# An attention block and a top-1 expert layer in one kernel: nine tiles of the experts placed between the two passes

## The chip, the cores and the metric

One core of one Trainium2 chip. The time is the device time of one execution in microseconds (us). All times inside an execution are counted from the start of the profiled span.

## The reference, cut to what matters

The input is `H`, 16 sequences of 256 tokens with 128 features (4096 tokens), float32. Two residual blocks follow each other.

```python
x = H
x = x + attn(layernorm(x), W_qkv, b_qkv, W_proj, b_proj, gamma, beta)   # its result has the attention's input added
x = x + ffn(layernorm(x), Wr, W1, W2)

def attn(H, ...):                     # linear attention, 16 heads of 8
    q, k, v = split(H @ W_qkv.T + b_qkv); q, k = elu(q) + 1, elu(k) + 1
    kv = einsum('bhnd,bhnv->bhdv', k, v); k1 = k.sum(tokens)
    out = (q @ kv) / clip(sum(q * k1), 1e-6)
    out = out @ W_proj.T + b_proj
    return layernorm(out) * gamma + beta + H

def ffn(x, Wr, W1, W2):               # 8 experts, hidden 512; only the best expert of a token counts
    logits = x @ Wr; top_vals, top_idx = top_k(logits, 2)
    w = softmax(top_vals)[:, 0]
    return w * (gelu(x @ W1[top_idx[:, 0]]) @ W2[top_idx[:, 0]])
```

Each token goes through one expert. Which one is known only when its logits are there, so the kernel sorts the tokens by expert through DRAM.

## The kernel before, in words

**Attention pass.** The unit is a batch `b`: one sequence, two tiles of 128 tokens. A software pipeline of 26 steps (`pass_1`, L243) runs on every engine. In step `s` an engine does its part of batch `s - lag`, with lags from 1 to 6: TensorE's keys, values and queries at lag 3, the sums at 4, the projection at 5; ScalarE's squares and VectorE's `logit_a` and `rows` (the result x1) at lag 6. GpSimd computes the reciprocal standard deviations with a power (L421, L454), adds `beta` into `resid` (L444), and scatters. Each engine has its instructions in the order of the code, and waits for semaphores where it needs another engine.

**Sorting.** Batches are routed in groups of two; the last two batches are a group each (`GROUPS`, L53). VectorE finds the best expert of each token (`chosen`, L1045). TensorE turns that into ranks (`ranks`, L495) by matmuls with `seen`, the number of rows that each expert has had so far. VectorE makes the row number `pos` (L923). GpSimd then writes each tile of 128 rows into the DRAM tensor `expert_rows` with an indirect DMA (`scatter`, L397): 130 numbers a row, the token's x1, the difference of its two best logits, and its number. Each expert has a region of its own there, with 128 rows of padding ahead of it. `SCATTERS` (L273 to L278) gives one batch, two scatters, to each step from 9 on. The last of the 32 scatters belong to batches 14 and 15.

**Between the passes.** When the last group is counted (`count_ps`, L623), VectorE computes from the eight counts which rows and which expert each of the 39 tiles has: 13 small instructions (L1073 to L1092), most of them linked by a semaphore (`link`), up to `table_done`. 39 is the most that 4096 rows and 8 experts can need (32 + 7). TensorE fills its waiting time with matmuls whose result nobody reads (`keep_busy`, L628 to L633, 26 in number). SP waits for `table_done`, for the padding and for all scatters (L300 to L309), and then issues one gather of 128 rows after the other (`load_rows`, L302); from the 13th on it also waits for a buffer's count.

**Expert pass.** A pipeline of 49 steps over 39 tiles (`pass_2`, L247). For a tile: VectorE's statistics (L1118, L1123), GpSimd's power for one to three tiles at once (`TRIPLES`, L464 to L466), VectorE's `got_n` (L1114), TensorE's transpose (L640), ScalarE's copy `got_T` (L786), a copy of the expert's W1 into a fixed place by VectorE or ScalarE in turn (`load_w1`, L1097 and L765), TensorE's four hidden blocks (L646, traced as eight matmuls), ScalarE's Gelu (L782), TensorE's four result blocks (L656, eight again), VectorE's gate and residual (L1135), GpSimd's indirect store (L472). W1 and W2 of all experts are in SBUF from the start of the kernel on.

In PSUM the expert pass has two banks for each use in turn: transposes in banks 0 and 1, hidden in 2 and 3, results in 4 and 5 (L207 to L209). The counts, the ranks and the sums of the attention pass are parts of bank 4 (L197 to L199).

## Time and profile before

| | us |
|---|---|
| median of 3 runs | 195.90 |
| lowest, highest | 195.87, 196.83 |
| the profiled execution | 195.88 |
| its span | 194.2 |

| engine | busy us | share of the span |
|---|---|---|
| TensorE (PE) | 163.2 | 84% |
| TensorE weight loads (PEld) | 137.4 | 71% |
| VectorE (DVE) | 133.5 | 69% |
| GpSimd (POOL) | 130.6 | 67% |
| ScalarE (ACT) | 116.1 | 60% |

Busy time is that of instructions that compute or move data; waits are not in it. The mean granted TensorE clock is 0.962 of full speed. The shares are means over stages that differ: the attention pass ends at about 90 us, the run of expert tiles begins at about 113 us and ends at 185 us. The chain of waits gives 39% of the span to TensorE, 20% to GpSimd, 17% to issue, 8% to VectorE and 5% to DMA.

### The profile page before, as it was taken

To read this page: it belongs to the slowest core of one execution; us is meant where nothing else is said; L and a number is where in the kernel's file an instruction comes from. 1 tells how busy PE (TensorE), PEld (TensorE's weight loads), DVE (VectorE), ACT (ScalarE), POOL (GpSimd) and SP (SyncE) were. 2 spreads that over 40 slices of the span, in tenths; PEclk is the share of its full clock that TensorE was granted. 3 is DMA by queue.
4 is the path that set the end of the run, shared out by engine and by line. 5 is a ranking of instruction groups with operands and counts; after the bars stand their busy time and mean duration, and the time that the engine had idled before them with its cause. 6 is when DMAs were issued, how large, how long until landed. Compare 5 with 4: busy or idle time off the path is not lost.

```text
span 194.2 us, 4760 instructions
## 1 busy us (share of the span) xinstructions
PE 163.2 (84%) x1185; PEld 137.4 (71%) x1185; DVE 133.5 (69%) x631; ACT 116.1 (60%) x345; POOL 130.6 (67%) x184
## 2 busy tenths in 40 slices
PE   5669888999999999953069779999999999999910
PEld 2358756786787787842023579999999999999910
DVE  4788799999999999997550666667666675754200
ACT  4788887887888888532040336655656665575400
POOL 5563976479877777787870524888778677788540
PEclk9999999999999999999757999999999999999995
DMA  3999430000000110110111222333222120101100
GB/s 99 275 438 430 170 110 2 0 29 31 27 27 29 31 43 27 31 41 27 55 43 41 58 57 68 101 89 94 82 58 75 54 69 27 44 19 50 33 2 0
DMA packets 10137, 14.50 MB, mean 75 GB/s; under 512 B 2217, under 2 KB 8235, under 8 KB 9726
## 3 DMA queue, kind: packets, MB, share of 16 engines
q1 hardware_dynamic: 7328, 9.16, 14.5%
q0 software_dynamic: 2416, 4.77, 7.4%
q10 hardware_dynamic: 366, 0.27, 0.6%
q8 instruction: 11, 0.18, 0.4%
q14 instruction: 16, 0.13, 0.2%
HBM read 9.42 MB, written 5.22 MB: 75 GB/s over the span
## 4 chain that ended last, share of the span: by engine, by line
PE 39%; POOL 20%; issue 17%; DVE 8%; DMA 5%; ACT 4%; SPq 3%; POOLq 1%; ACTq 0%; DVEq 0%
PE bank L656 18%; POOL expert_rows L398 10%; PE banks_kv L646 9%; PE bank L646 8%; POOL resid L444 4%; POOL rstd L421 3%; DVE stat L878 2%; DMA x_sb<-x 2%; POOL rstd L454 2%; DMA got<-expert_rows 2%; SPq L303 1%; DMA expert_rows<-rows,pos 1%; DVE rows L984 1%; PE banks_kv L640 1%; SPq L306 1%
## 5 line engine op out<-in xcount | busy, mean ns | idle before, releaser
L472 POOL DMA_INDIRECT out<-done,got x39 | 39.8, 1021 | 12.5 <-issue 9.7
L656 PE MATMUL bank<-w_sb,hid 128*128 x312 | 41.5, 276 | 0.0
L656 PEld LDWEIGHTS bank<-w_sb,hid 128*128 128x128 f32 x312 | 37.9, 192 | 0.3
L398 POOL DMA_INDIRECT expert_rows<-rows,pos x32 | 32.1, 1004 | 8.4 <-issue 8.1
L1135 DVE SCALAR_TENSOR_TENSOR done<-bank,gate,got 128x128 f32<-128x128 f32 x39 | 13.6, 348 | 13.4 <-PE bank L656 13.4
L646 PE MATMUL banks_kv<-got_T,w_tile 128*128 128x128 f32 x160 | 21.1, 275 | 0.0
L769 ACT COPY w_tile<-w_sb 128x512 f32 x19 | 11.7, 618 | 14.3 <-DVE tile_row L1092 8.3
L646 PE MATMUL bank<-got_T,w_tile 128*128 128x128 f32 x152 | 20.1, 275 | 0.0
L646 PEld LDWEIGHTS banks_kv<-got_T,w_tile 128*128 128x128 f32 x160 | 19.4, 192 | 0.0
L782 ACT ACTIVATE hid<-banks_kv 128x512 f32<-128x512 f32 x20 | 11.9, 597 | 11.9 <-PE banks_kv L646 11.9
L613 PE MATMUL banks_proj<-wpj,attnT 128*128 128x265 f32 x64 | 18.7, 386 | 0.0
L557 PE MATMUL banks_kv<-wkv,xnT 128*128 128x264 f32 x64 | 18.7, 386 | 0.0
L646 PEld LDWEIGHTS bank<-got_T,w_tile 128*128 128x128 f32 x152 | 18.5, 192 | 0.0
L1101 DVE COPY w_tile<-w_sb 128x512 f32 x20 | 8.9, 445 | 12.3 <-PE banks_kv L646 7.8
L485 PE MATMUL bank<-ones_b 128*128 128x512 bf16 x39 | 13.1, 508 | 4.7 <-DVE tile_row L1092 2.5
L1118 DVE BATCH_NORM_STATS2 stat<-got 128x6 f32<-128x128 f32 x39 | 11.1, 285 | 7.2 <-DMA got<-expert_rows 7.0
L421 POOL TENSOR_TENSOR rstd<-var_eps,neg_half 128x2 f32<-128x2 f32 x16 | 11.5, 716 | 5.1 <-ACT squares L715 5.0
L464 POOL TENSOR_SCALAR var_eps<-moments 128x3 f32<-128x3 f32 (+2 forms) x16 | 4.0, 249 | 16.0 <-DVE moments L1123 15.7
L1114 DVE TENSOR_SCALAR got_n<-got,moments,rstd 128x128 f32<-128x128 f32 x39 | 14.2, 365 | 0.7 <-POOL rstd L466 0.6
L744 ACT ACTIVATE xn<-x_sb,nb,rstd 128x128 f32<-128x128 f32 x32 | 14.1, 489 | 1.0 <-DVE nb L866 1.0
L705 ACT ACTIVATE xx<-xn,moments,grow 128x128 f32<-128x128 f32 x32 | 13.9, 486 | 0.3 <-POOL resid L444 0.2
L466 POOL TENSOR_TENSOR rstd<-var_eps,neg_half 128x3 f32<-128x3 f32 (+2 forms) x16 | 13.0, 811 | 1.3
(170 smaller groups left out, 392.1 us busy)
## 6 DMA issues: line engine op xcount, KB each, us to landing
w_sb<-w SPq DMA_DIRECT2D x2, 2048.0 KB, 15.5
got<-expert_rows SPq DMA_DIRECT2D x39, 65.0 KB, 1.8
x_sb<-x SPq DMA_DIRECT2D x1, 1024.0 KB, 8.5
out<-done,got POOLq DMA_INDIRECT x39
expert_rows<-pad_rows POOLq DMA_DIRECT2D x1, 520.0 KB, 5.3
x_sb<-x SPq DMA_DIRECT2D x1, 512.0 KB, 6.5
expert_rows<-rows,pos POOLq DMA_INDIRECT x32, 2.4
x_sb<-x SPq DMA_DIRECT2D x2, 128.0 KB, 3.4
```

The costliest lines, as they stand in the source:

```text
L398: g.indirect_dma_start(out=rows_dram, in_=rows[:, b, t, :], out_offset=bass.IndirectOffsetOnAxis(ap=pos[:, b, t:t + 1], axis=0), in_offset ...
L421: g.tensor_tensor(rstd2[:, b6, :], var_eps2[:, b6, :], neg_half[:, 0:TB], ALU.pow)\
L472: g.indirect_dma_start(out=out, out_offset=bass.IndirectOffsetOnAxis(ap=got[:, t9, TOKEN:TOKEN + 1].bitcast(I32), axis=0), in_=done[:, t9, ...
L485: t_.matmul(out, ones_b[:, 0:P], ones_b[:, :], start=True, stop=True)
L557: mm = t_.matmul(kv_ps[t][:, 0:KVW], xnT[:, h, P * t:P * t + P], wkv[:, 0:KVW], start=False, stop=True)
L613: mm = t_.matmul(proj_ps[t][:, 0:PJW], attnT[:, h, P * t:P * t + P], wpj[:, :], start=False, stop=True)
L646: mm = t_.matmul(hid_ps[h][:, c, :], w1_tile[:, t5 % W1_SLOTS, P * c:P * c + P], got_T[:, h, :], start=True, stop=True)
L656: mm = t_.matmul(y_ps[h], hid[:, h, c, :], w2_sb[:, bass.ds(expert * HID + P * c, P)], start=c == 0, stop=c == CH - 1)
L705: i = a.activation(xx[:, b % 2, t, :], xn[:, b % 4, t, :], ACT.Identity, bias=moments1[:, b, t, 0:1], scale=grow1[:, b, t:t + 1])
L744: i = a.activation(xn[:, b1 % 4, t, :], x_tile(b1, t), ACT.Identity, bias=nb1[:, b1, t:t + 1], scale=rstd1[:, b1, t:t + 1])
L1114: v.tensor_scalar(got_n[:, t % 3, :], got[:, t, 0:D], moments3[:, t, 0:1], rstd3[:, t:t + 1], ALU.subtract, ALU.mult).then_inc(S["got_n_do ...
L1135: v.scalar_tensor_tensor(done[:, t8, :], y_ps[t8 % 2], gate[:, t8:t8 + 1], got[:, t8, 0:D], ALU.mult, ALU.add).then_inc(S["done_ready"], 1)
```

## The change

The rows of the first eight batches are counted on their own: a count matmul in step 15 and a second table on VectorE, spread over steps 15 to 18 (`early_tiles_of_experts`, `early_bounds`, `early_table`, `rows_done_early`). 2048 rows over 8 experts give at least 9 tiles that are full whatever the routing is (`EARLY`). SP gathers those nine when the scatters of batches 0 to 7 are down, and loads the W1 of each from DRAM, in sets of three. They are the first 128 rows, the second and so on of their expert's region, so they need no padding. They have tiles in SBUF, semaphores and code of their own on every engine. The other rows follow in 30 tiles, counted from the end of each region; the table subtracts the tiles already done (`n_done`). `keep_busy` between the passes goes. ScalarE loads the table of Gelu after step 20 and not after the row table. The result of a tile goes to PSUM banks 5 and 6.

The statistics of the early sets stand on VectorE in step 20, after it and after step 21; their powers on GpSimd after the first scatter of batch 12 and ahead of those of batches 14 and 15; their stores on GpSimd after the last scatter (the first three) and in steps 3 to 8 of the expert pass. The ranks of the last two groups, `select_ranks` and `number_rows` move out of the steps, and the last count stands behind `early_result(1)` on TensorE. The diff, cut to its core:

```diff
-    NT = TOK // P + E - 1
+    NT_ALL = TOK // P + E - 1
...
+    EARLY_B = 8
+    EARLY = -(-(EARLY_B * SEQ - E * (P - 1)) // P)
+    NT = NT_ALL - EARLY
+    EARLY_SETS = [(0, 3), (3, 6), (6, EARLY)]
...
-        def pass_1(step):
-            for s in range(NB + LAG + 3):
+        def pass_1(first, last, step):
+            for s in range(first, last + 1):
                 step(s, lambda lag: s - lag if 0 <= s - lag < NB else None)
...
+        EARLY_STORES_FIRST = 3
+
+        FINISH_EARLY = {0: 6, 2: 7, 3: 8}
+        POWER_AFTER = (NB - 4, 0)
...
+            sp.wait_ge(S["padding_in"], 16)
+            sp.wait_ge(S["early_table_done"], 1)
+            sp.wait_ge(S["early_scattered"], 16 * EARLY_B * TB)
+            for t in range(EARLY):
+                row = sp.value_load(early_row[t:t + 1, 0:1], min_val=0, max_val=E * REGION - P)
+                sp.dma_start(early_got[:, t, :], rows_dram[bass.ds(row, P), :]).then_inc(got_in[t], 16)
+            for t in range(EARLY):
+                expert = sp.value_load(early_expert[t:t + 1, 0:1], min_val=0, max_val=E - 1)
+                sp.dma_start(early_w1[:, t, :], w1[:, bass.ds(expert * HID, HID)]).then_inc(early_w1_in[early_set(t)], 16)
...
-            sp.wait_ge(S["padding_in"], 16)
-            sp.wait_ge(S["scattered"], 16 * NB * TB)
+            sp.wait_ge(S["early_moments_done"], len(EARLY_SETS))
+            sp.wait_ge(S["scattered"], 16 * (NB - EARLY_B) * TB)
...
             pass_2(step)
+            sp.wait_ge(S["early_stored"], 16 * EARLY)
...
-                 .then_inc(S["scattered"], 16)
+                 .then_inc(S["early_scattered" if b < EARLY_B else "scattered"], 16)
+
+            def early_power(n):
+                lo, hi = EARLY_SETS[n]
+                pool.wait_ge(S["early_eps_added"], n + 1)
+                g.tensor_tensor(early_rstd[:, lo:hi], early_var[:, lo:hi], neg_half[:, 0:hi - lo], ALU.pow)\
+                 .then_inc(S["early_rstd_done"], 1)
+
+            def early_store(t):
+                pool.wait_ge(S["early_out_ready"], t + 1)
+                pool.sem_inc(S["passed_gate"], 1)
+                g.indirect_dma_start(
+                    out=out, out_offset=bass.IndirectOffsetOnAxis(
+                        ap=early_got[:, t, TOKEN:TOKEN + 1].bitcast(I32), axis=0),
+                    in_=early_out[:, t, :], in_offset=None, bounds_check=TOK - 1, oob_is_err=False)\
+                 .then_inc(S["early_stored"], 16)
...
-                        if b >= NB - 2:
-                            pool.sem_inc(S["last_rows_leave"], 1)
+                        if b == NB - 2:
+                            early_power(1)
+                        if b == NB - 1:
+                            early_power(2)
                         for t in range(TB):
                             scatter(b, t)
+                            if (b, t) == POWER_AFTER:
+                                early_power(0)
...
-            pass_1(step)
+            pass_1(0, LAST_STEP, step)
+            for t in range(EARLY_STORES_FIRST):
+                early_store(t)
...
+                if EARLY_STORES_FIRST <= s < EARLY:
+                    early_store(s)
+                if t9 == 0:
+
+                    pool.wait_ge(S["early_stored"], 16 * EARLY)
...
+                if s == place_step(EARLY_B) + 1:
+
+                    pe.wait_ge(S["kvsum_done"], s - 3)
+                    pe.wait_ge(S["seen_done"], EARLY_GROUP + 1)
+                    t_.matmul(count_ps, ones_h[:, :], seen[:, :], start=True, stop=True)\
+                      .then_inc(S["early_count_in_ps"], 1)
...
-                if n is not None and place_step(GROUPS[n][1]) == GROUPS[n][1] + 5:
+                if n is not None and n < len(GROUPS) - 2 and place_step(GROUPS[n][1]) == GROUPS[n][1] + 5:
                     ranks(n, s)
...
+            def turn_early(t):
+                pe.wait_ge(S["early_n_done"], t + 1)
+                t_.transpose(got_ps[t % 2], early_n[:, t % 3, :], ident[:, :]).then_inc(S["early_turned"], 1)
+
+            def early_hidden(t):
+                h = t % 2
+                pe.wait_ge(S["early_T_done"], t + 1)
+                lo, hi = EARLY_SETS[early_set(t)]
+                pe.wait_ge(early_w1_in[early_set(t)], 16 * (hi - lo))
+                for c in range(CH):
+                    mm = t_.matmul(hid_ps[h][:, c, :], early_w1[:, t, P * c:P * c + P], early_T[:, h, :],
+                                   start=True, stop=True)
+                mm.then_inc(S["early_hid_in_ps"], 1)
+
+            def early_result(t):
+                h = t % 2
+                expert = pe.value_load(early_expert[t:t + 1, 0:1], min_val=0, max_val=E - 1)
+                pe.wait_ge(S["early_hid_done"], t + 1)
+                if t >= 2:
+                    pe.wait_ge(S["early_out_ready"], t - 1)
+                for c in range(CH):
+                    mm = t_.matmul(y_ps[h], early_hid[:, h, c, :], w2_sb[:, bass.ds(expert * HID + P * c, P)],
+                                   start=c == 0, stop=c == CH - 1)
+                mm.then_inc(S["early_y_in_ps"], 1)
+
+            def count_rows():
+                pe.wait_ge(S["seen_done"], len(GROUPS))
+                pe.wait_ge(S["pos_sel_done"], len(GROUPS))
+                t_.matmul(count_ps, ones_h[:, :], seen[:, :], start=True, stop=True).then_inc(S["counts_in_ps"], 1)
+
+            pass_1(0, NB + 4, step)
+
+            pe.wait_ge(S["early_table_done"], 1)
             pe.wait_ge(S["ffn_in"], 32)
-            pe.wait_ge(S["table_done"], 1)
-
-            keep_busy(BUSY_BETWEEN, bank[3][:, :])
-            for b in (1, 2):
-                pe.wait_ge(S["last_rows_leave"], b)
-                keep_busy(BUSY_BETWEEN, bank[3][:, :])
-            pe.wait_ge(S["scattered"], 16 * NB * TB)
-            keep_busy(BUSY_BEFORE_TILES, bank[3][:, :])
+            pe.wait_ge(S["phik_done"], NB)
+            pe.wait_ge(S["phiq_done"], NB)
+            pe.wait_ge(S["logit_b_done"], NB)
+            ranks(len(GROUPS) - 2, NB + 4)
+            turn_early(0)
+            turn_early(1)
+            early_hidden(0)
+            turn_early(2)
+            early_hidden(1)
+            ranks(len(GROUPS) - 1, NB + 5)
+            pe.wait_ge(S["attn_done"], NB)
+            early_result(0)
+            turn_early(3)
+            early_hidden(2)
+            pe.wait_ge(S["x1_done"], NB)
+            pe.wait_ge(S["logit_a_done"], NB)
+            early_result(1)
+            count_rows()
+            for t in range(4, EARLY + 2):
+                if t < EARLY:
+                    turn_early(t)
+                if t - 1 < EARLY:
+                    early_hidden(t - 1)
+                early_result(t - 2)
...
+            def normalise_early(t):
+                n = early_set(t)
+                act.wait_ge(S["early_nb_done"], n + 1)
+                if t >= 3:
+                    act.wait_ge(S["early_turned"], t - 2)
+                a.activation(early_n[:, t % 3, :], early_got[:, t, 0:D], ACT.Identity,
+                             bias=early_nb[:, t:t + 1], scale=early_rstd[:, t:t + 1]).then_inc(S["early_n_done"], 1)
+
+            def early_rows(t):
+                act.wait_ge(S["early_turned"], t + 1)
+                a.copy(early_T[:, t % 2, :], got_ps[t % 2]).then_inc(S["early_T_done"], 1)
+
+            def early_gelu(t):
+                act.wait_ge(S["early_hid_in_ps"], t + 1)
+                a.activation(early_hid[:, t % 2, :, :], hid_ps[t % 2], ACT.Gelu).then_inc(S["early_hid_done"], 1)
+
+            def early_tanh_of(n):
+                lo, hi = EARLY_SETS[n]
+                act.wait_ge(S["early_gap_done"], n + 1)
+                a.activation(early_tanh[:, lo:hi], early_gap[:, lo:hi], ACT.Tanh, scale=0.5)\
+                 .then_inc(S["early_tanh_done"], 1)
...
+            pass_1(0, NB + 4, step)
             act.wait_ge(S["pool_const"], 2)
             a.activation(table_taker[:, :], ident[:, 0:1], ACT.Gelu)
+            pass_1(NB + 5, LAST_STEP, step)
+            normalise_early(0)
+            normalise_early(1)
+            early_rows(0)
+            normalise_early(2)
+            early_tanh_of(0)
+            for t in range(1, EARLY + 1):
+                if t < EARLY:
+                    early_rows(t)
+                early_gelu(t - 1)
+                if t + 2 < EARLY:
+                    normalise_early(t + 2)
+                if t + 2 in (EARLY_SETS[1][0], EARLY_SETS[2][0]):
+                    early_tanh_of(1 if t + 2 == EARLY_SETS[1][0] else 2)
+                if t == EARLY - 3:
+                    act.wait_ge(S["ffn_in"], 32)
+                    act.wait_ge(S["table_done"], 1)
+                    load_w1(1)
+                    load_w1(3)
...
+            def read_early_count():
+                v.memset(early_reached[:, 0:1], 1.0)
+                dve.wait_ge(S["early_count_in_ps"], 1)
+                v.scalar_tensor_tensor(early_f[:, :], count_ps, 1.0 / P, tiles_const[:, :], ALU.mult, ALU.subtract)\
+                 .then_inc(S["early_count_read"], 1)
+
+            def early_tiles_of_experts():
+
+                dve.wait_ge(S["early_count_read"], 1)
+                chain(v.tensor_scalar(early_f[:, :], early_f[:, :], 0.5 / P - 0.5, 1.5 * WHOLE, ALU.add, ALU.add))
+                chain(v.tensor_scalar_add(early_tiles[:, :], early_f[:, :], -1.5 * WHOLE))
+                chain(v.tensor_tensor(early_m[:, :, :], early_tiles[:, :].unsqueeze(1).to_broadcast([P, E, E]),
+                                      upto[:, :, :], ALU.mult))
+                v.tensor_reduce(early_upto[:, :], early_m[:, :, :], AX.X, ALU.add).then_inc(S["early_step"], 1)
+                steps[0] += 1
...
+            def early_bounds():
+                dve.wait_ge(S["early_step"], steps[0])
+                v.tensor_scalar(early_reached[:, 1:E + 1], early_upto[:, :], tile_no[:, 0:1], None, ALU.is_le)
+                chain(v.tensor_tensor(early_before[:, :], early_upto[:, :], early_tiles[:, :], ALU.subtract))
+                v.tensor_tensor(early_mine[:, :], early_reached[:, 0:E], early_reached[:, 1:E + 1], ALU.subtract)
+                v.scalar_tensor_tensor(early_base[:, :], early_before[:, :], -float(P), first_row[:, :],
+                                       ALU.mult, ALU.add).then_inc(S["early_step"], 1)
+                steps[0] += 1
...
+            def early_table():
+                dve.wait_ge(S["early_step"], steps[0])
+                v.tensor_reduce(early_passed[:, :], early_reached[:, 1:E + 1], AX.X, ALU.add)
+                chain(v.scalar_tensor_tensor(early_sel[:, :], early_base[:, :], tile_begin[:, 0:1], early_mine[:, :],
+                                             ALU.add, ALU.mult))
+                v.tensor_scalar_min(early_expert[:, :], early_passed[:, :], float(E - 1))
+                with nc.allow_low_precision("row numbers are whole and below 2^24"):
+                    v.tensor_reduce(early_row[:, :], early_sel[:, :], AX.X, ALU.add)\
+                     .then_inc(S["early_table_done"], 1)
...
+            def early_moments_of(n):
+                lo, hi = EARLY_SETS[n]
+                for t in range(lo, hi):
+                    dve.wait_ge(got_in[t], 16)
+                    v.bn_stats(early_stat[:, t, :], early_got[:, t, 0:D]).then_inc(S["early_stats_done"], 1)
+                for t in range(lo, hi):
+                    dve.wait_ge(S["early_stats_done"], t + 1)
+                    i = v.bn_aggr(early_moments[:, t, :], early_stat[:, t, :])
+                i.then_inc(S["early_moments_done"], 1)
+                dve.wait_ge(S["early_moments_done"], n + 1)
+                v.tensor_scalar_add(early_var[:, lo:hi], early_moments[:, lo:hi, 1], LN_EPS)\
+                 .then_inc(S["early_eps_added"], 1)
+
+            def early_prepare(n):
+                lo, hi = EARLY_SETS[n]
+                dve.wait_ge(S["early_rstd_done"], n + 1)
+                v.scalar_tensor_tensor(early_nb[:, lo:hi], early_moments[:, lo:hi, 0], -1.0, early_rstd[:, lo:hi],
+                                       ALU.mult, ALU.mult).then_inc(S["early_nb_done"], 1)
+                v.tensor_tensor(early_gap[:, lo:hi], early_got[:, lo:hi, DIFF], early_rstd[:, lo:hi], ALU.mult)\
+                 .then_inc(S["early_gap_done"], 1)
...
+            def finish_early(t):
+                n = early_set(t)
+                dve.wait_ge(S["early_gate_done"], n + 1)
+                dve.wait_ge(S["early_y_in_ps"], t + 1)
+                v.scalar_tensor_tensor(early_out[:, t, :], y_ps[t % 2], early_gate[:, t:t + 1], early_got[:, t, 0:D],
+                                       ALU.mult, ALU.add).then_inc(S["early_out_ready"], 1)
...
+                if s == NB + 4:
+                    early_moments_of(0)
...
+                if s == place_step(EARLY_B) + 1:
+                    read_early_count()
...
-                    select_ranks(n)
                     difference(n)
-                    number_rows(n)
-
-            pass_1(step)
+                    if n < len(GROUPS) - 2:
+                        select_ranks(n)
+                        number_rows(n)
+                if s == place_step(EARLY_B) + 1:
+                    early_tiles_of_experts()
+                if s == place_step(EARLY_B) + 2:
+                    early_bounds()
+                if s == place_step(EARLY_B) + 3:
+                    early_table()
+                if s == place_step(EARLY_B) + 4:
+                    rows_done_early()
...
+            pass_1(0, NB + 4, step)
+            select_ranks(len(GROUPS) - 2)
+            number_rows(len(GROUPS) - 2)
+            early_prepare(0)
+            early_moments_of(1)
+            pass_1(NB + 5, NB + 5, step)
+            early_moments_of(2)
+            early_prepare(1)
+            select_ranks(len(GROUPS) - 1)
+            number_rows(len(GROUPS) - 1)
+            early_gates(0)
+            finish_early(0)
...
-            link(v.tensor_scalar_add(n_tiles[:, :], tiles_f[:, :], -WHOLE))
+            finish_early(1)
+            dve.wait_ge(S["n_done_done"], 1)
+            link(v.scalar_tensor_tensor(n_tiles[:, :], tiles_f[:, :], -WHOLE, n_done[:, :], ALU.add, ALU.subtract))
...
             load_w1(0)
+            early_prepare(2)
+            finish_early(2)
             load_w1(2)
+            early_gates(1)
+            finish_early(3)
+            finish_early(4)
+            finish_early(5)
+            early_gates(2)
...
+                if s in FINISH_EARLY:
+                    finish_early(FINISH_EARLY[s])
```

## Rows read from the trace of the kernel before

**Rows 1.** Busy time by stage: engines, PEclk, DMA share, GB/s

```profile
60.00:70.00 10.00, 9.98 (x66) 8.00 (x66) 9.24 (x39) 8.87 (x33) 7.50 (x9) 1.00 0.12 37
...
93.00:94.00 1.00, 0.00 (x0) 0.00 (x0) 0.21 (x2) 0.00 (x0) 0.81 (x3) 1.00 0.20 67
94.00:95.00 1.00, 0.00 (x0) 0.00 (x0) 0.93 (x6) 0.00 (x0) 0.99 (x1) 0.59 0.00 0
...
104.00:105.00 1.00, 1.00 (x5) 0.40 (x4) 0.00 (x0) 0.00 (x0) 0.00 (x0) 0.79 0.00 0
...
108.00:109.00 1.00, 0.28 (x1) 0.09 (x1) 0.70 (x4) 0.27 (x1) 0.71 (x2) 1.00 0.28 67
...
130.00:140.00 10.00, 10.00 (x92) 10.00 (x92) 6.62 (x29) 6.08 (x15) 7.97 (x10) 1.00 0.29 81
```

**Rows 2.** Timeline of TensorE around the gap, 86 to 120 us

```profile
90.58 0.17 PE L511 MATMUL bank<-chosen,before 128*128 128x16 f16 x1
...
98.84 8.52 PE L485 MATMUL bank<-ones_b 128*128 128x512 bf16 x26 [2.48 <-DVE tile_row L1092]
...
113.65 1.06 PE L646 MATMUL banks_kv<-got_T,w_tile 128*128 128x128 f32 x8
```

**Rows 3.** The chain of waits: start us, us, what

```profile
100.39 2.63 DMA expert_rows<-rows,pos
103.10 0.46 SPq L303
...
121.74 0.89 PE banks_kv L646 x8
...
178.62 0.89 PE banks_kv L646 x8
...
183.19 1.94 PE bank L656 x16
```

**Rows 4.** Timeline of SP's queue, 103 to 120 us

```profile
104.04 16.23 SPq L306 DMA_DIRECT2D got<-expert_rows  x15
```

**Rows 5.** Timeline of GpSimd, 86 to 120 us

```profile
92.03 0.97 POOL L398 DMA_INDIRECT expert_rows<-rows,pos  x1 [0.30 <-issue]
...
93.95 1.04 POOL L398 DMA_INDIRECT expert_rows<-rows,pos  x1 [0.19 <-issue]
...
119.27 0.88 POOL L466 TENSOR_TENSOR rstd<-var_eps,neg_half 128x3 f32<-128x3 f32 x1
```

**Rows 6.** Timeline of VectorE, 60 to 120 us

```profile
70.84 0.17 DVE L979 TENSOR_TENSOR logit_a<-banks_proj,rstd 128x16 f32<-128x16 f32 x1 [0.31 <-POOL rstd L421]
...
78.36 0.60 DVE L956 TENSOR_TENSOR attn<-bank,rden 128x256 f32<-128x256 f32 x1
...
96.40 0.17 DVE L1076 SCALAR_TENSOR_TENSOR tiles_f<-bank,tiles_const 128x8 f32<-128x8 f32 x1
...
98.54 0.15 DVE L1092 TENSOR_REDUCE tile_row<-row_sel 128x1 int32<-128x8 f32 x1
99.73 0.60 DVE L1101 COPY w_tile<-w_sb 128x512 f32 x1 [1.04 <-issue]
...
105.91 0.29 DVE L1118 BATCH_NORM_STATS2 stat<-got 128x6 f32<-128x128 f32 x1 [4.64 <-DMA got<-expert_rows]
```

**Rows 7.** DMA issues by line: KB each, us to landing

```profile
got<-expert_rows SPq DMA_DIRECT2D x39, 65.0 KB, 1.8
...
x_sb<-x SPq DMA_DIRECT2D x1, 256.0 KB, 4.6
```

**Rows 8.** Timeline of ScalarE, 70 to 120 us

```profile
72.93 0.88 ACT L744 ACTIVATE xn<-x_sb,nb,rstd 128x128 f32<-128x128 f32 x2
...
99.63 1.26 ACT L769 COPY w_tile<-w_sb 128x512 f32 x2 [8.28 <-DVE tile_row L1092]
100.92 1.28 ACT L775 ACT_TABLE_LOAD   x1
...
111.44 0.60 ACT L782 ACTIVATE hid<-bank 128x512 f32<-128x512 f32 x1 [0.26 <-PE bank L646]
```

84 lines of the change are left out of this document (71 added, 13 removed).

## The prediction

> **What bounds the kernel now.** I read the busy shares by stage first, then the chain of waits, then the timelines of the engines between 86 and 120 us. The shares [rows 1] show three stages. In the attention pass TensorE is busy 9.98 of 10 us, VectorE 9.24 and GpSimd 7.50: all three are near their limit. In the expert pass TensorE is busy 10.00 of 10 and nothing else is over 8: it alone is the bound. Between them TensorE does little: its last matmul of the attention pass proper starts at 90.58 us and the unbroken run of the expert pass begins at 113.65 [rows 2], 23 us in which its useful work is a few rank and count matmuls and two tiles.
>
> The chain of waits [rows 3] says what sets both ends. The late end: the hidden matmuls of a tile start at 121.74, and fifteen pairs of tiles later at 178.62, so a tile costs 56.88 / 30 = 1.896 us, 39 of them in all; the last matmul ends at 185.13 (183.19 + 1.94). The early end: the last scatter leaves at 100.39 and is down 2.63 us later, SP reads its first row number at 103.10, and only then do the gathers leave [rows 3, 4]. The scatters are a GpSimd queue: from 87 us on one follows another, 92.03, 93.95 and on, with one rstd power between [rows 5]. So two things can bring the end forward: fewer tiles behind the last scatter, or an earlier last scatter. The change does the first and makes the second worse.
>
> **The change part by part.** The sum is made against the profiled execution: 195.88 us, span 194.2; the median of the runs is 195.90, so nothing has to be carried over.
>
> *Nine tiles leave the expert pass.* 9 x 1.896 = **-17.1 us** [rows 3], if the stretch from the first late tiles to the end stays bound by TensorE. It does: what each late tile asks of each engine is the same. The 26 matmuls that kept TensorE busy go too; TensorE waited for other things there, so they cost nothing themselves.
>
> *VectorE's second row table inside the attention pass.* Steps 15 to 18 get 17 small instructions, some linked by a semaphore. The table of before is 13 of the same kind and takes 96.40 to 98.69, 2.29 us [rows 6], so I price them at 2.4 us. Per step VectorE idles 0.31 us before logit_a [rows 6], four times 1.2 in all. Exposed: 2.4 - 1.2 = **1.2 us** shift of all that follows. Bounds: 0 (GpSimd and TensorE have slack against VectorE that takes up all of it) and 2.4 (none of the idle time is recovered). I take the middle, as both rows point to it. TensorE's count matmul, one of the 0.17 us kind, is hidden beside the others.
>
> *SP.* The early table is ready at the end of step 17, where step 18 starts at 78.36 before [rows 6]; with the shift, 79.6. The scatters of batch 7 leave in step 16 and are down before that. Then SP issues 9 gathers and 9 weight loads, each with a value load, where before it stood in one wait. Its pitch is 16.23 / 14, less the last issue, 1.13 us [rows 4], and the first leaves 0.94 after the wait ends (103.10 to 104.04). Gathers: 80.7 to 89.8. Weights: 90.8, 91.9, 93.0 for the first set, whose landing TensorE waits for as one. A 65 KB gather lands in 1.8 us; a 256 KB load of x took 4.6 in heavy traffic [rows 7]. Bounds 1.8 and 4.6; I take 2.8, nearer the gather, since the stretch before TensorE's gap moves only 67 GB/s [rows 1]. First set down: **95.8**. Second 99.2, third 102.6, both before they are used.
>
> *GpSimd.* Three rstd powers of three columns go between the last scatters. Scatter to scatter with a power between is 93.95 - 92.03 = 1.92 us, and without one 0.97 + 0.30 of issue = 1.27, so 0.65 each for a power of two columns; one of three columns alone takes 0.88 [rows 5], which makes it some 0.8. 3 x 0.8 = **2.4 us** on the queue. They wait for VectorE's early statistics (eps at about 91, 95.4 and 99.3), each before the queue gets there (93, 98.4, 101.8). Last scatter: 100.39 + 1.2 + 2.4 = 104.0, down at 106.7; first late gather at 107.8, against 104.04 before.
>
> *Early tiles on the other engines.* Statistics of one set: three of 0.29 [rows 6], their aggregates and the links, 1.4 us of VectorE. The first set stands in step 20 and holds up x1 of batch 14, so the last projection ends at 92.8 and not 90.6; rstd of batch 15 waits in GpSimd's queue until 95.1 anyway, so this costs nothing. ScalarE's Gelu table load (1.28 us [rows 8]) moves to before the last squares and ends at 91.9, under that same cover. First rstd 93.8, first two normalisations (0.44 each, half of the 0.88 pair [rows 8]) 94.1 to 95.0, transpose, copy: ready at 95.3, before the weights.
>
> *TensorE from 95.8 on.* Hidden(0) and hidden(1), 0.9 each, to 97.6. The last ranks wait for chosen (97.5), 97.8. Result(0) to 98.8. Transpose(3) needs the second set's rstd: power at 98.4 to 99.3, VectorE 99.4, ScalarE 100.0, so 100.3. Hidden(2), result(1): 102.2, and only then the count: **102.4**. The table takes 2.3 us and has finish(1), 0.35, in it: 105.1. That is before the scatters are down (106.7), so the late count costs nothing, with 1.6 us to spare.
> Meanwhile hidden(3) to result(3): 106.2. Transpose(6) needs early_prepare(2), which on VectorE stands behind the table and the first w1 copy. The copy starts 1.04 us after the table and takes 0.60 [rows 6]: nb at 106.9, TensorE resumes at 107.9 (1.7 us lost). ScalarE's two w1 copies (1.26 us [rows 8] plus 0.5 to 0.9 for the value load) stand ahead of copy(7): another 1.1 us lost. Result(8) ends at **117.5**: 7 tiles x 1.896 = 13.3, lost 1.8 after what overlaps.
> *The join.* VectorE is at the late tile 0 when finish(5) is done, 112.1; from first statistics (105.91 [rows 6]) to the unbroken run (113.65) took 7.74 before, which gives 119.9. By TensorE: result(8) 117.5, transposes, copy 0.27, two hidden, Gelu 0.60 [rows 8], result(0), transpose(3): the hidden matmuls of late tile 2 start at **121.1**. I take the later.
>
> *Sum.* 121.1 - 113.65 = +7.45; -17.1; together -9.6. 195.9 - 9.6 = **186.3 us**. Its own range is 184 to 188.5.
>
> **The clock, against a rule.** The row: after 3.5 us without a matmul the granted clock fell from 1.00 at 93 us (2.4 GHz) to 0.59 and then 0.50 (1.2 GHz), and the run of 26 filler matmuls from 98.84 on [rows 2] brought it back: 0.79 in the stretch from 104 to 105, so at about 104.4 [rows 1]. At 108 to 109, with TensorE busy only 0.28, it stayed 1.00 [rows 1]. In the changed kernel the longest gap is 93.1 to 94.7, so I count no fall in the sum. The Trainium skill (TensorE: Matmul & The Clock Gate, "HAM oscillation — how this bites in real kernels") describes a kernel whose short bursts of matmuls, with waits for loads between, fall back to half clock at every wait; that speaks against this change, which trades an unbroken filler for bursts. By the row the sum has 0 for it, by that rule up to the 12.4 us of the last rival below.
>
> **The rivals.**
> *Clock dips once (13%).* The clock falls at about 94 us as before, and the first tiles run at half. For: before it fell at 94, and TensorE is idle half of 91 to 95 still. Against: the gap is broken. Hidden(0), hidden(1), result(0), hidden(2), result(1) take 0.9 more each until it is back 5.6 us later (98.84 to 104.4); count at 103.5 to 105, table up to 107.6, late start up to 2.5 later: **188.3**.
> *Refill at the join (10%).* VectorE blocks in finish(7) and finish(8) inside steps 2 and 3, so the late pipeline starts to fill only when result(8) is out. For: the waits are in VectorE's order. Against: the first two late normalisations stand ahead of them. 7.74 us of fill from 117.9 gives 125.6, 4.5 later: **190.8**.
> *Everything packs (10%).* No shift in the attention pass, no stalls between early tiles: 102.4 + 13.3 = 115.7, late run 1.8 earlier, and 1.2 more: **183.0**.
> *It does not do what it says (3%).* The first weights come so late that early tiles run after the last gathers: 39 tiles behind the same point, **196**.
> *Slower: half clock for all nine tiles (4%).* The matmuls never come dense enough to bring the clock back. From 95.8, nine tiles at 3.79 us end at 129.9 and not 117.5: 186.3 + 12.4 = **198.7**. For: gaps at 98.8, 106.2 and 111.9. Against: at half clock TensorE would be busy nearly without a gap, and that is what brought the clock back at 104. The early stretch holds 21.7 us with 17.1 of work in it, so 4.6 of slack; the gain of 9.6 is used up when 14.2 / 1.896 = 7.5 tiles run at half clock.
>
> **How the numbers follow.** Forecast 60%, the rivals as given. The range takes the forecast, the packed case, the dip and the refill case and leaves out the last two and the edges: **182.5 to 191**. A measurement of this kernel can tell about 0.5% from no change, 1 us. Faster by over that: 60 + 13 + 10 + 10 = 93%. Same: the 3% of the fourth. Slower: 4%.
>
> **What would show each step.** Right: 30 tiles in the unbroken run at 1.896; SP's gathers from about 80 and weights from about 91; first early hidden matmul near 96; GpSimd's last scatter near 104 with three powers in its queue; the count matmul near 102 and the table before the last landing; two gaps on TensorE behind w1 copies; result(8) near 117.5; granted clock 1.00 throughout. Wrong: the attention pass shifted by over 2.4 us; a clock of 0.50 past 100 us; over 2 us of TensorE idle between result(8) and the late run, waiting for VectorE; GpSimd waiting for early statistics, which would push the last scatter past 105; or late tiles at more than 1.9 us each, where early stores fill GpSimd's queue.

## The result, and the profile after

| | before | after |
|---|---|---|
| median, us | 196.12 (195.87 to 196.83, 4 runs) | 190.22 (189.62 to 190.50, 4 runs) |
| the profiled execution, its span | 195.88, 194.2 | 189.62, 187.8 |
| ratio, 95% interval | | 0.970 (0.968 to 0.971) |

Faster by 3%, and inside the range, but 3.9 us above the forecast of 186.3. In a later series on another chip the same kernel took 188.70 us (187.87 to 189.02, 5 runs), 0.960 (0.957 to 0.963) of the kernel before; that run, after_again, is the one that the experiments are compared with. The ratios, here and below, leave out the runs in the chip's slower state, so they can differ from the quotient of the medians in the third digit.

The rows of the prediction's own steps first. The shares by stage of the kernel after (columns: stretch, its length, busy us of TensorE, its weight loads, VectorE, ScalarE and GpSimd with the number of instructions, granted clock, DMA share, GB/s):

```profile
60.00:70.00 10.00, 9.98 (x67) 7.94 (x66) 9.23 (x41) 8.77 (x30) 7.89 (x10) 1.00 0.11 35
92.00:93.00 1.00, 1.00 (x3) 0.67 (x4) 0.86 (x7) 0.38 (x2) 0.87 (x1) 0.50 0.87 197
101.00:102.00 1.00, 1.00 (x9) 0.94 (x8) 0.45 (x4) 0.52 (x2) 0.94 (x1) 0.50 0.86 234
102.00:103.00 1.00, 1.00 (x10) 1.00 (x10) 0.01 (x1) 0.46 (x2) 0.86 (x1) 0.90 0.91 344
130.00:140.00 10.00, 8.76 (x77) 8.38 (x76) 5.52 (x25) 5.62 (x13) 6.31 (x8) 1.00 0.22 59
140.00:150.00 10.00, 10.00 (x90) 10.00 (x91) 7.03 (x31) 5.76 (x15) 8.53 (x10) 1.00 0.30 81
```

Against [rows 1] the attention pass is as full as it was. The clock is not: it is at half (1.2 GHz) from 92 to about 102 us, while TensorE is busy. And the expert pass, 10.00 busy of 10 before in 130 to 140, has 8.76 here; from 140 on it is full again.

SP's queue and the start of the chain's third part:

```profile
80.90 9.26 SPq L363 DMA_DIRECT2D early_got<-expert_rows  x9
90.95 9.64 SPq L366 DMA_DIRECT2D early_w<-w  x9
108.15 1.51 SPq L374 DMA_DIRECT2D got<-expert_rows  x2
```

```profile
93.57 3.78 DMA early_w<-w
...
127.79 3.63 DMA out<-early_out,early_got
```

Nine gathers leave from 80.90, nine weight loads from 90.95, the first late gather at 108.15 (104.04 before, [rows 4]). The third weight load takes 3.78 us to land, at 97.35. TensorE's timeline (start, duration, line and operation; in brackets the idle time before it and what ended it):

```profile
90.03 0.44 PE L686 MATMUL bank<-ident,regrouped 128*128 128x128 f32 x2 [2.05 <-DVE regrouped L1242]
92.00 0.38 PE L720 MATMUL banks_proj<-bias,ones_b 128*128 128x265 bf16 x1 [1.53 <-DVE rows L1258]
...
97.48 2.04 PE L738 MATMUL banks_kv<-early_T,early_w 128*128 128x128 f32 x8 [1.12 <-DMA early_w<-w]
...
104.64 0.17 PE L756 MATMUL bank<-seen,ones_h 128*128 128x8 f16 x1
...
109.53 0.33 PE L730 MATMUL bank<-ident,early_n 128*128 128x128 f32 x1 [0.88 <-ACT early_n L926]
...
117.28 1.15 PE L749 MATMUL bank<-w_sb,early_hid 128*128 x8
...
121.93 1.06 PE L798 MATMUL banks_kv<-got_T,w_tile 128*128 128x128 f32 x8
...
125.78 1.15 PE L810 MATMUL bank<-w_sb,hid 128*128 x8 [0.90 <-ACT hid L971]
...
137.66 0.33 PE L792 MATMUL bank<-ident,got_n 128*128 128x128 f32 x1 [1.09 <-DVE got_n L1419]
```

Where 26 fillers stood [rows 2] TensorE now has the early tiles, the first at 97.48. Eight matmuls take 2.04 us there and 1.06 at 121.93: the clock. Around its fall TensorE had stood 2.05 and 1.53 us with 0.44 of work between. From 121.93 to 179.01, the end of the last matmul, the late run is broken at 125.78 and at 137.66, with smaller holes beside. GpSimd's timeline says by what:

```profile
104.56 0.97 POOL L471 DMA_INDIRECT expert_rows<-rows,pos  x1 [0.30 <-issue]
...
110.15 0.97 POOL L486 DMA_INDIRECT out<-early_out,early_got  x1 [2.06 <-DVE early_out L1195]
114.87 0.24 POOL L558 TENSOR_SCALAR var_eps<-moments 128x1 f32<-128x1 f32 x1 [3.74 <-DVE moments L1428]
...
118.69 1.08 POOL L486 DMA_INDIRECT out<-early_out,early_got  x1 [0.22 <-issue]
...
121.25 1.12 POOL L486 DMA_INDIRECT out<-early_out,early_got  x1 [0.20 <-issue]
122.67 1.14 POOL L486 DMA_INDIRECT out<-early_out,early_got  x1 [0.30 <-issue]
...
124.17 0.73 POOL L560 TENSOR_TENSOR rstd<-var_eps,neg_half 128x2 f32<-128x2 f32 x1
...
127.79 0.97 POOL L486 DMA_INDIRECT out<-early_out,early_got  x1 [0.30 <-issue]
...
132.32 1.08 POOL L571 DMA_INDIRECT out<-done,got  x1 [2.31 <-DVE done L1440]
...
135.98 0.26 POOL L558 TENSOR_SCALAR var_eps<-moments 128x3 f32<-128x3 f32 x1
136.33 0.89 POOL L560 TENSOR_TENSOR rstd<-var_eps,neg_half 128x3 f32<-128x3 f32 x1
...
141.13 0.27 POOL L558 TENSOR_SCALAR var_eps<-moments 128x3 f32<-128x3 f32 x1
```

and VectorE's stands between the two:

```profile
124.93 0.34 DVE L1419 TENSOR_SCALAR got_n<-got,moments,rstd 128x128 f32<-128x128 f32 x1 [1.18 <-POOL rstd L560]
125.19 0.34 DVE L1440 SCALAR_TENSOR_TENSOR done<-bank,gate,got 128x128 f32<-128x128 f32 x1
...
137.26 0.35 DVE L1419 TENSOR_SCALAR got_n<-got,moments,rstd 128x128 f32<-128x128 f32 x1 [2.97 <-POOL rstd L560]
```

The last scatter leaves at 104.56, three early stores follow, then GpSimd is idle for 3.74 us, though three more early tiles are coming out. The other six stores stand in steps 3 to 8 of the late pass, beside powers that VectorE waits for: the power of tiles 5 and 6 (124.17) is behind the stores of 121.25 and 122.67, so VectorE normalises a tile late, at 124.93, and `done` of late tile 0, next in its order, is late too. The page puts TensorE's gap at 125.78 down to ScalarE's `hid`, whose event was the last; but that Gelu belongs to the next tile, and result(2) needs the PSUM bank that `done`(0) empties at 125.53; in after_again the same break, 0.89 us, is put down to `done`. The second break: after its last early store (127.79) GpSimd may not write late rows to `out` before the early ones are down, 3.63 us later; it stands 2.31 us, and the power of 136.33 is behind the three stores that were held up. VectorE waits 2.97 us for it and TensorE 1.09. From there on a power comes every 5.15 us (135.98 to 141.13) for three tiles, against 3 x 1.896 = 5.69 of TensorE: GpSimd works off a backlog by only 0.18 us a tile.

### The profile page after: what moved, and what is told of

It is laid out like the page before. It is cut to its first block, busy times and chain, and to the rows that moved or that the text cites. A ratio compares the mean times of both kernels' runs of the same rounds, so it can differ in the third digit from the quotient of the medians.

```text
span 187.8 us, 4733 instructions
## 1 busy us (share of the span) xinstructions
PE 160.3 (85%) x1160; PEld 137.2 (73%) x1160; DVE 130.1 (69%) x640; ACT 116.8 (62%) x350; POOL 130.0 (69%) x183
## 4 chain that ended last, share of the span: by engine, by line
PE 29%; POOL 19%; issue 18%; DVE 12%; SPq 6%; DMA 6%; ACT 4%; POOLq 1%; DVEq 1%; ACTq 0%
POOL expert_rows L471 6%; PE bank L798 5%; PE banks_proj L810 5%; PE banks_kv L798 5%; PE bank L810 4%; POOL resid L536 3%; POOL rstd L513 3%; SPq L362 2%; DMA x_sb<-x 2%; DVE stat L1067 2%; PE banks_kv L738 2%; DMA early_w<-w 2%; SPq L363 2%; PE bank L738 2%; DMA out<-early_out,early_got 2%
## 5 line engine op out<-in xcount | busy, mean ns | idle before, releaser
L571 POOL DMA_INDIRECT out<-done,got x30 | 30.2, 1005 | 11.9 <-issue 7.3
L810 PE MATMUL bank<-w_sb,hid 128*128 x120 | 16.0, 276 | 0.9 <-ACT hid L971 0.9
L798 PE MATMUL banks_kv<-got_T,w_tile 128*128 128x128 f32 x120 | 16.0, 276 | 0.2 <-ACT got_T L975 0.2
L810 PE MATMUL banks_proj<-w_sb,hid 128*128 x120 | 16.0, 277 | 0.0
L810 PEld LDWEIGHTS bank<-w_sb,hid 128*128 128x128 f32 x120 | 14.6, 192 | 1.1 <-issue 1.1
L798 PEld LDWEIGHTS banks_kv<-got_T,w_tile 128*128 128x128 f32 x120 | 14.6, 192 | 0.5 <-ACT got_T L975 0.5
L810 PEld LDWEIGHTS banks_proj<-w_sb,hid 128*128 128x128 f32 x120 | 14.6, 192 | 0.1
L642 PE MATMUL bank<-v_sb,phi_k 128*128 128x144 f32 x64 | 11.0, 295 | 3.3 <-DVE phi_k L1311 2.9
L642 PEld LDWEIGHTS bank<-v_sb,phi_k 128*128 128x128 f32 x64 | 9.5, 190 | 5.7 <-DVE phi_k L1311 5.0
L486 POOL DMA_INDIRECT out<-early_out,early_got x9 | 9.3, 1035 | 4.2 <-DVE early_out L1195 2.4
```

What stands on the lines that cost most here:

```text
L486: g.indirect_dma_start(out=out, out_offset=bass.IndirectOffsetOnAxis(ap=early_got[:, t, TOKEN:TOKEN + 1].bitcast(I32), axis=0), in_=early_ ...
L571: g.indirect_dma_start(out=out, out_offset=bass.IndirectOffsetOnAxis(ap=got[:, t9, TOKEN:TOKEN + 1].bitcast(I32), axis=0), in_=done[:, t9, ...
L642: mm = t_.matmul(sum_ps, phi_k[:, h, t, :], v_sb[:, h, t, :], start=t == 0, stop=t == TB - 1)
L798: mm = t_.matmul(hid_ps[h][:, c, :], w1_tile[:, t5 % W1_SLOTS, P * c:P * c + P], got_T[:, h, :], start=True, stop=True)
L810: mm = t_.matmul(y_ps[h], hid[:, h, c, :], w2_sb[:, bass.ds(expert * HID + P * c, P)], start=c == 0, stop=c == CH - 1)
```

## The experiments

Twelve kernels, in three series; each ratio is to the kernel before in the same series (medians 196.04, 196.01 and 196.12 us). The first four were run on one chip, the next four on a second, the last four on a third, so a difference of medians is cleanest within a series. Two moments of each profiled execution say more than the total: when the first late hidden matmuls start, and what lies from there to the end of the last matmul. The first is the early side, the second the late run; 57.5 is the least that was seen for it. The columns after the clock are from the profiled execution; the three moments are starts.

| kernel | us (median) | ratio, 95% | clock at half | offset | first early hidden | result(8) | first late hidden | to the last end |
|---|---|---|---|---|---|---|---|---|
| after | 190.22 | 0.970 (0.968, 0.971) | 92.0 to 102.2 | 0.47 | 97.48 | 117.28 | 118.90 | 60.11 |
| after_again | 188.70 | 0.960 (0.957, 0.963) | 91.1 to 101.4 | 0.67 | 96.94 | 116.71 | 118.33 | 60.08 |
| stores6 | 186.24 | 0.951 (0.947, 0.954) | 89.8 to 100.1 | 0.96 | 97.34 | 116.36 | 117.98 | 57.51 |
| fill_gaps | 186.31 | 0.951 (0.949, 0.954) | never | 0.02 | 96.56 | 114.89 | 116.50 | 59.24 |
| fill_stores6 | 186.02 | 0.952 (0.948, 0.956) | never | 0.45 | 96.76 | 115.30 | 116.92 | 58.09 |
| weights_first | 187.24 | 0.954 (0.952, 0.957) | 90.4 to 100.6 | 0.13 | 95.99 | 115.89 | 117.51 | 58.80 |
| prepare_first | 187.60 | 0.957 (0.955, 0.959) | 89.1 to 99.4 | 0.07 | 96.54 | 114.88 | 116.49 | 60.53 |
| stores_345 | 186.05 | 0.949 (0.947, 0.951) | never | 0.47 | 97.08 | 115.34 | 116.96 | 58.72 |
| prep_345 | 184.76 | 0.943 (0.941, 0.945) | never | 0.04 | 96.35 | 113.58 | 115.20 | 59.04 |
| all_346_no_fill | 185.25 | 0.945 (0.942, 0.948) | 90.7 to 101.0 | 0.61 | 97.22 | 115.57 | 117.19 | 57.54 |
| all_346 | 183.70 | 0.937 (0.934, 0.939) | never | 0.29 | 96.94 | 113.80 | 115.42 | 57.76 |
| all_346_weights | 183.69 | 0.937 (0.934, 0.940) | never | 0.29 | 96.22 | 113.76 | 115.38 | 57.75 |

An offset has to be known before two traces are compared. TensorE's matmuls of the attention pass stand later than in the profiled execution of the kernel before by an amount that is there from step 5 on, ahead of any new instruction, and differs from execution to execution; in before_no_fill, whose code is that of before up to the row table, it is 0.27 us. The same matmul before and after:

```profile
61.66 0.65 PE L567 MATMUL bank<-kv_sb,phi_q 128*128 128x144 f32 x4
```

```profile
62.13 0.65 PE L676 MATMUL bank<-kv_sb,phi_q 128*128 128x144 f32 x4
```

The column "offset" has it for each kernel, and "net" below means that it has been taken off. Why it differs was not followed.

### stores6: six early stores ahead of the late pass

My theory after the result: the breaks of the late run are GpSimd's early stores beside the powers. The rival: the breaks are a refill of the pipeline, which no store changes.

```diff
-        EARLY_STORES_FIRST = 3
+        EARLY_STORES_FIRST = 6
```

> The changed kernel with six of the early stores ahead of GpSimd's part of the expert pass instead of three (the other three stay in steps 6 to 8). Theory S (the late run lost its 2.7 us because GpSimd's queue, filled by early stores and then held by the wait for their landing, gave the powers of tiles 5-6 and 10-12 too late): the two holes on TensorE near 125 and 137 us go, the last matmul ends 2 to 2.7 us earlier, about 187.7 us in all. Rival R (the holes are a refill that any late start has, as VectorE and ScalarE catch up): the holes stay, 190.2. Second rival: the six stores delay the first late power (114.9) and the late run starts 1 us later, 190 to 191.

186.24 us. GpSimd uses its idle time (112.55, 114.13), and the power of tiles 5 and 6 comes at 121.70 and not 124.17:

```profile
112.55 0.97 POOL L486 DMA_INDIRECT out<-early_out,early_got  x1 [1.21 <-issue]
114.13 0.97 POOL L486 DMA_INDIRECT out<-early_out,early_got  x1 [0.61 <-issue]
...
121.70 0.72 POOL L560 TENSOR_TENSOR rstd<-var_eps,neg_half 128x2 f32<-128x2 f32 x1
...
128.62 1.08 POOL L571 DMA_INDIRECT out<-done,got  x1 [1.03 <-DVE done L1440]
```

The long breaks are gone: the late run is 57.51 long against 60.08 and 60.11, so the place of the stores and the wait behind them cost **2.6 us**, within the 2 to 2.7 that I expected. The total is lower than my 187.7, which started from 190.2: against after_again it is 2.5 us less. The first late hidden matmuls start 0.35 earlier there, 0.64 net, on a side that the edit does nothing to speed up; what differs there is the moment of the clock.

### fill_gaps: matmuls that keep the clock

The other suspect is the clock. 23 matmuls whose result nobody reads are put into TensorE's four gaps.

```diff
+                    if s == NB + 4:
+                        keep_busy(6, bank[3][:, :])
...
+                if s == NB + 3:
+                    pe.wait_ge(S["phiq_done"], NB)
+                    keep_busy(8, bank[3][:, :])
...
+            keep_busy(4, bank[3][:, :])
             turn_early(1)
+            keep_busy(5, bank[3][:, :])
```

> The changed kernel with 23 filler matmuls (128x512, bf16, results unread) in TensorE's gaps between 88 and 97 us: 8 after the ranks of step 19, 6 before the last projection, 4 and 5 around the first early transposes. Theory C (the clock fell at 92 us because of those gaps, and half clock until 102 costs the early tiles time that reaches the end): granted clock 1.00 throughout, count matmul at 102.3 and not 104.6, table 105.0, result(8) 115.9, 2.4 us earlier in all, 187.8. Rival P (the early stretch is bound by the weights' landing and by the last scatter, and half clock is hidden): the clock stays up and the time stays within 0.5 us of 190.2. Rival X (fillers stand ahead of real matmuls and delay them): slower than 190.7.

186.31 us. The shares at the place where the clock fell and where the first tiles run:

```profile
92.00:93.00 1.00, 1.00 (x10) 0.61 (x8) 0.85 (x6) 0.13 (x1) 1.00 (x2) 1.00 0.69 224
...
100.00:101.00 1.00, 1.00 (x9) 0.98 (x9) 0.22 (x2) 1.00 (x3) 0.69 (x2) 1.00 0.90 271
```

The clock stays at 1.00. The count comes at 101.91 and not 103.95, and the first late hidden matmuls start 1.8 us earlier than in after_again, 1.2 net. Another 0.8 is won in the late run (59.24). The first break, 0.89 us, is as it was; the second is 0.22 and not 1.07, because GpSimd's wait for the landing of the early stores is 1.44 us long and not 2.31 (see weights_first), which the fillers are not shown to have caused. So the fall does cost something here, 1.2 us net on the early side.

### fill_stores6: both

> Both edits, the 23 fillers and six stores ahead of the expert pass. If the two costs are independent, the gains add: 2.5 and 2.4, about 185.3 us. If the earlier start only moves the wait to GpSimd's queue (stores, landing wait), the sum is less, 186.5 to 187.5.

186.02 us, 0.952 (0.948 to 0.956): no better than either alone. The gains don't add. Against stores6 the late hidden matmuls start 1.1 us earlier, 0.55 net, as the clock of stores6 fell and came back early. The late run, 58.09, is 0.6 longer: it has two small breaks of 0.3 us, near 135.7 and 136.9, and GpSimd's landing wait is 1.52 us long against 1.03 in stores6. That this wait is what is late next is what the trace shows.

### before_no_fill: what the fillers of before were worth

The prediction said that the 26 fillers cost nothing to remove. The rival: they hide half clock, which would make them part of what the change gives up. The kernel before without them (and without the three waits that space them); nothing of the computation is left out.

```diff
-            keep_busy(BUSY_BETWEEN, bank[3][:, :])
-            for b in (1, 2):
-                pe.wait_ge(S["last_rows_leave"], b)
-                keep_busy(BUSY_BETWEEN, bank[3][:, :])
-            pe.wait_ge(S["scattered"], 16 * NB * TB)
-            keep_busy(BUSY_BEFORE_TILES, bank[3][:, :])
```

> The kernel before without its 26 filler matmuls between the passes and without the two waits on GpSimd that paced them. My prediction's claim (they cost nothing themselves, TensorE waited for other things) says at least no gain. Theory C: the clock is at half when the tiles begin at 108 us and stays there for about 5 us of matmuls; two to three tiles cost double, 2 to 4 us more, 198 to 200. Rival: the first tiles wait for VectorE's and GpSimd's start-up anyway, so half clock there is hidden, within 0.7 us of 196.1.

```profile
89.00:90.00 1.00, 0.50 (x4) 0.34 (x3) 0.90 (x6) 0.37 (x1) 0.69 (x2) 0.76 0.00 0
...
112.00:113.00 1.00, 1.00 (x7) 1.00 (x6) 0.81 (x5) 0.54 (x3) 0.50 (x1) 0.50 0.29 67
113.00:114.00 1.00, 1.00 (x9) 1.00 (x9) 0.51 (x4) 0.41 (x1) 0.29 (x2) 0.79 0.28 67
```

```profile
88.75 0.44 PE L577 MATMUL bank<-ident,regrouped 128*128 128x128 f32 x2 [1.92 <-DVE regrouped L964]
89.69 0.38 PE L611 MATMUL banks_proj<-bias,ones_b 128*128 128x265 bf16 x1 [0.50 <-ACT attnT L724]
...
108.48 0.45 PE L634 MATMUL bank<-ident,got_n 128*128 128x128 f32 x1 [11.85 <-DVE got_n L1108]
...
109.73 1.91 PE L640 MATMUL banks_kv<-got_T,w_tile 128*128 128x128 f32 x8
...
114.39 1.06 PE L640 MATMUL banks_kv<-got_T,w_tile 128*128 128x128 f32 x8
```

196.58 us, 1.003 (1.001 to 1.005), so 0.1 to 1.0 us more. The clock stays at half until 113.4, and the first two tiles take 1.91 and 1.90 us each for their hidden part, but hidden(2) starts at 114.39 against 113.65 [rows 2], 0.5 later net: the start-up of the late pipeline, in which TensorE waits anyway, hides most of it. The last matmul ends 0.4 us later, 0.27 of it the offset. The claim holds within that.

The trace shows one thing more. The clock fell at 89.6 us, behind gaps of 1.92 and 0.50 us, though the code up to there is that of before, whose profiled execution held full clock over gaps of 1.91 and 0.50 until 94.2. So the moment of the fall is not one of the kernel before either: over its 37 executions in the three series the mean granted clock runs from 0.937 to 0.963, and the execution that I had read, at 0.962, is near the top.

### weights_first: the first three weights ahead of the gathers

```diff
+            def load_early_w1(t):
+                expert = sp.value_load(early_expert[t:t + 1, 0:1], min_val=0, max_val=E - 1)
+                sp.dma_start(early_w1[:, t, :], w1[:, bass.ds(expert * HID, HID)]).then_inc(early_w1_in[early_set(t)], 16)
+            for t in range(3):
+                load_early_w1(t)
             for t in range(EARLY):
                 row = sp.value_load(early_row[t:t + 1, 0:1], min_val=0, max_val=E * REGION - P)
...
-            for t in range(EARLY):
+            for t in range(3, EARLY):
                 expert = sp.value_load(early_expert[t:t + 1, 0:1], min_val=0, max_val=E - 1)
```

> The changed kernel with SP loading the first set's three weights ahead of the nine gathers. Theory W (TensorE's early start is gated by the landing of the first weights, 97.35 us, where the rows are ready at 96.3): first hidden matmul 1.1 us earlier, and count, table and result(8) with it, 189.1 us. Rival R (half clock, GpSimd's last scatter and its landing wait are the gates behind it): the first hidden matmul is earlier but the end is within 0.5 us of 190.2. Second rival: the gathers, now 3.4 us later, reach VectorE's first statistics (89.9) too late: slower by up to 1 us.

187.24 us, nearly 2 us below the 189.1 that I expected from 190.2, and 1.5 below after_again. TensorE's first early tile starts when the rows are there, at 95.99, not when the weights are (96.94 in after_again). Of that lead 0.4 is net, and of the 0.8 at the first late hidden matmuls 0.3. The late run is shorter by 1.3, its second break being absent. The traces show why it went. GpSimd's first late store, which waits until the early stores are down, in weights_first, fill_gaps and prepare_first:

```profile
129.54 1.08 POOL L576 DMA_INDIRECT out<-done,got  x1 [0.94 <-DVE done L1445]
```

```profile
129.04 1.08 POOL L571 DMA_INDIRECT out<-done,got  x1 [1.44 <-DVE done L1447]
```

```profile
130.33 1.08 POOL L571 DMA_INDIRECT out<-done,got  x1 [2.72 <-DMA out<-early_out,early_got]
```

`done`(0) is finished over 5 us before in the first two (in weights_first at 124.1), so there too it is the landing that is waited for. In the five kernels whose stores stand alike, wait and late run go together:

| kernel | landing wait | second break | late run |
|---|---|---|---|
| weights_first | 0.94 | none | 58.80 |
| fill_gaps | 1.44 | 0.22 | 59.24 |
| after_again | 2.31 | 1.07 | 60.08 |
| after | 2.31 | 1.09 | 60.11 |
| prepare_first | 2.72 | 1.50 | 60.53 |

1.78 us less wait is 1.73 us less late run. Why the landing itself differs (3.63 us for the last early store in the kernel after, 2.76 in fill_gaps) stays open; that this edit made it shorter is not shown, so only the 0.3 us net on the early side can be put down to it.

### prepare_first: the third set's normalisation ahead of the row table

```diff
             finish_early(1)
+            early_prepare(2)
...
             load_w1(0)
-            early_prepare(2)
```

> The changed kernel with early_prepare(2) on VectorE ahead of the rest of the row table instead of behind it and the first w1 copy. Theory D (TensorE's hole from 108.5 to 109.5 us and the slow tile after it come from that place in VectorE's order): the hole goes, result(8) 0.9 us earlier, 189.3 us; the table 0.2 us later, which costs nothing. Rival: the early tiles then run into ScalarE's w1 copies, which wait for the table, and nothing is won: 190.2.

187.60 us. The gap of 0.88 us at 109.53 is gone and result(8) comes 1.8 us earlier than in after_again, 1.2 net (a part of it can be the clock, which came back at 99.4 and not 101.4). Only 1.1 us arrive at the end, and the interval touches that of after_again: the late run is 60.53, the longest of all, with the longest landing wait, 2.72 us, and a second break of 1.50.

### stores_345 and prep_345: the last stores in steps 3, 4 and 5

On top of fill_stores6 the last three stores are placed closer to the start of the late pass; prep_345 has early_prepare(2) ahead as well.

```diff
-                if EARLY_STORES_FIRST <= s < EARLY:
-                    early_store(s)
+                if 3 <= s < 6:
+                    early_store(s + 3)
```

> Fillers, six stores ahead, and the last three early stores in steps 3, 4 and 5 of the expert pass instead of 6, 7 and 8. Theory S says what is left on TensorE at 136.5 us (0.5 us) comes from the stores' landing wait and GpSimd's full queue behind it (1.71 us a tile against TensorE's 1.90, so it catches up only slowly): with the stores done 1.5 us earlier the hole goes, 185.5 us against 186.0. Rival: the store in step 5 now delays the power of tiles 5 and 6, and the hole comes back near 123 us, 186 to 187.

> The same with early_prepare(2) ahead of the row table. If D and S are right and independent: 0.9 to 1.4 us less than the kernel before it in this list, 184.2 to 184.8. If GpSimd's queue is the bound of the late start, no gain.

The rival was right for stores_345: 186.05 us. The store of step 5 is ahead of the power of tiles 5 and 6 again, and TensorE's break behind `done`(0) is 1.16 us. prep_345 wins what it should over that, 1.3 us (also net at the first late hidden matmuls, both at full clock), and keeps the break (1.17). It is the same mechanism as in the kernel after, brought about by one single store.

### after_again, all_346, all_346_no_fill, all_346_weights

The last series puts the parts together with the store of step 5 moved to 6, and repeats the kernel after beside it.

```diff
-        EARLY_STORES_FIRST = 3
+        EARLY_STORES_FIRST = 6
+        LAST_STORES = {3: 6, 4: 7, 6: 8}
...
-                if EARLY_STORES_FIRST <= s < EARLY:
-                    early_store(s)
+                if s in LAST_STORES:
+                    early_store(LAST_STORES[s])
```

with early_prepare(2) ahead (as in prepare_first) in all three, the fillers in all_346 and all_346_weights, and the weights order in all_346_weights.

> The changed kernel once more, beside the next three on one chip. If its 190.2 us is what it gives on any chip: 189.6 to 190.5. If the moment at which the clock falls (91.98 us in its trace, 89.1 to 90.7 in the traces of stores6, weights_first and prepare_first) differs by execution, and the time with it, it should spread more, 188 to 190.5, and part of the gain seen in those three is not theirs.

> Fillers, six stores ahead, early_prepare(2) ahead of the table, and the last three early stores in steps 3, 4 and 6, so that none stands ahead of the power of tiles 5 and 6. Theory S: both holes of the late run go, 1.2 us less than prep_345, 183.6 us. Rival: the landing wait, 1.3 us later again, brings back the hole near 135 us: 184.3 to 184.8.

> The same without the fillers. Theory C: half clock from about 90 to 100 us costs 1.5 to 2.5 us at the end, 185.1 to 186.1, with more spread from run to run. Rival P: hidden behind the scatters and the weights, within 0.5 us of the run with fillers.

> The run with all edits and, besides, the first set's weights ahead of the gathers. In the traces with fillers TensorE waited 0.2 to 0.4 us for weights, and then 0.4 for the second set's rows, whose power GpSimd gives at 98 to 99 us. Theory: that power is the gate, so at most 0.3 us is won, 183.3 to 183.8. Rival: the weights were the gate of the whole early stretch, 1 us less.

after_again spread from 187.87 to 189.02, below the 189.6 to 190.5 of the first expectation: 190.22 is not what the kernel gives in every series.

GpSimd of all_346, the best version: **183.70 us** (183.46 to 184.09), 0.937 (0.934 to 0.939) of the kernel before and 5.0 us less than the kernel after in the same series (after_again):

```profile
111.85 0.97 POOL L487 DMA_INDIRECT out<-early_out,early_got  x1 [0.30 <-issue]
...
119.85 0.82 POOL L561 TENSOR_TENSOR rstd<-var_eps,neg_half 128x2 f32<-128x2 f32 x1
120.87 1.05 POOL L487 DMA_INDIRECT out<-early_out,early_got  x1 [0.19 <-issue]
124.08 0.23 POOL L559 TENSOR_SCALAR var_eps<-moments 128x3 f32<-128x3 f32 x1 [2.17 <-DVE moments L1436]
...
125.48 1.27 POOL L572 DMA_INDIRECT out<-done,got  x1 [0.20 <-issue]
```

From 99 to 116 us GpSimd goes from one instruction to the next without a wait, each late power is on time, and in its wait of 2.17 us before 124.08 it is GpSimd that waits for VectorE, and not the other way round. The first late store leaves at 125.48. Without the fillers the same kernel takes 185.25: with the stores out of the way **the clock's fall costs 1.5 us**. The early side alone shows the same: 1.8 (117.19 against 115.42), 1.5 net. With the weights first it is 183.69: nothing won, although the first tile starts 0.7 earlier, as the count comes at 102.19 and 102.16 in both. What is next there is the second set's normalisation, behind GpSimd's power.

The wait for the landing of the early stores was not taken away by itself: late tiles write rows of early ones again in `out`, and the order of the two must hold.

## Why the prediction was right and where it was wrong

| step | predicted | measured |
|---|---|---|
| shift of the attention pass | 1.2 | 1.41, of it 0.47 the offset; 0.94 net, and 0.91 to 0.95 in all twelve traces with early tiles |
| SP: gathers, weights | 80.7, 90.8 | 80.90, 90.95 |
| first set landed | 95.8 | 97.35 |
| rows of the first tile ready | 95.3 | 96.3 |
| granted clock | 1.00 throughout | 0.50 from 92.0 to 102.2 |
| count, table | 102.4, 105.1 | 104.64, 107.41 |
| last scatter, first late gather | 104.0, 107.8 | 104.56, 108.15 |
| result(8) ends | 117.5 | 118.3 |
| hidden of late tile 2 | 121.1 | 121.93 |
| nine tiles off the late run | -17.1 | -14.4: 1.896 a tile, but 2.7 lost in the breaks |
| total | 186.3 | 189.62 profiled, 190.22 median |

With its own terms corrected the sum closes: 186.3 + 0.8 at the join + 2.7 in the late run = 189.8, against 189.62 in the profiled execution (0.47 of the 0.8 is the offset, which no step could foresee). That the median lies in the range is not a sign that the sum held: 190.2 is there because the range took in a dip of the clock and a refill at the join, and the refill, priced at nearly the same 190.8, did not happen.

**The step that failed** is "if the stretch from the first late tiles to the end stays bound by TensorE. It does". Its reason, that a late tile asks the same of each engine, is true and not enough: nine early stores had been added to GpSimd's queue. I priced GpSimd's three new powers and never its nine stores, nor the wait for their landing; the last sentence of the prediction names early stores that fill GpSimd's queue as what would make it wrong, and gives it no time. stores6 shows the cause: one number changed, and 2.6 of the 2.7 us are back. The wait for the landing alone moved the late run by 1.7 us between kernels whose stores stand alike.

**The clock** was the second miss: "I count no fall in the sum". I had read the one fall in the trace of before, behind 3.5 us without a matmul, and looked for one gap as long. It fell at gaps of 2.05 and 1.53 us, and it fell between 89.1 and 92.0 in all six profiled executions with early tiles and without fillers. The second of these gaps is of the change's making (0.50 us before, at 89.41): TensorE's last projection waits for x1 behind the statistics of the first early set, which I had counted as free since nothing on the path waited for it. But the fall does not need that gap: in before_no_fill it came at 89.6 behind gaps of 1.92 and 0.50. My reading rested on one execution of the kernel before, and that one had kept its clock longer. That is the rival "clock dips once", which I gave 13% and 188.3; it came out much as I had drawn it (once, back at 102, 1.2 to 1.5 us at the first late tile and 1.5 at the end), but from 92 and not 94, and beside the stores and not in place of them. The rule of the Trainium skill that I set against the change (TensorE: Matmul & The Clock Gate, "HAM oscillation — how this bites in real kernels"), that short bursts with waits between them lose full clock, was nearer to the trace than my reading of one row; its picture of a fall at every wait did not come about, as the clock fell once and the early tiles brought it back.

**Sizes that were off.** The weights: 3.8 us to land instead of 2.8, in the bounds of 1.8 to 4.6; I had taken the traffic before the gap (67 GB/s) and not the traffic that the loads make themselves, 197 GB/s at 92 us. The other 0.6 of the 1.55 by which the first set was late is that the third weight's 3.78 us run from 93.57 and not from 93.0. Putting the weights first starts the first tile 0.4 to 0.7 us earlier net (weights_first, all_346_weights). The rows of the first tile: 1.0 late, as the projection's matmuls at half clock held up ScalarE's squares. The table came 2.3 late, at 107.41, when by the 2.63 us of before the scatters were down at 107.2: the 1.6 us that I had counted to spare are gone. It cost nothing further, as TensorE was still at early tiles. At result(8), 0.8 late, two errors nearly cancel: with the clock kept (fill_gaps) it ends at 115.9, 1.6 earlier than I had it, 1.1 of it since the stalls that I laid between early tiles (1.7 and 1.1) were smaller than that; in the kernel after 2.4 are taken back (117.28 against 114.89 at its start), 0.45 by the offset and the rest by half clock and later weights.

**Right**: 30 late tiles at 1.896 where nothing broke them, SP's early loads within 0.2 us, the last scatter within 0.6, a gap behind early_prepare(2) (prepare_first took it away), the fillers of before (1.003), and no refill at the join: the first late hidden matmuls start 1.6 us after result(8)'s in every kernel of the table.

**What stays open.** The two series give the kernel after 0.970 and 0.960, intervals that don't meet. The two profiled executions differ by 0.57 us at the first late hidden, 0.77 net, and by nothing in the late run. The moment of the clock's fall and the landing of the first weights (97.35, and 96.94 as start) differ in the same direction. The clock is at half for 10.2 us in each of the six traces, so an earlier fall leaves less of it to the early tiles: net of the offset the fall comes at 88.9, 90.5 and 91.5 in stores6, after_again and after, whose early side has the same code, and the first late hidden matmuls at 117.0, 117.7 and 118.4. That this is the cause is argued and not shown. Open too are why the offset differs and why the early stores' landing does.

## What to carry to other kernels

Ask of every queue that a change adds work to, not only of the bounding engine, how much faster than the bound it runs: GpSimd needed 5.15 us where TensorE needed 5.69, so a backlog of a few stores took many tiles to work off and came back as breaks of the bounding engine far from the edit. Stores that nobody waits for belong into the queue's idle time, and an instruction in an in-order queue is to be placed by what is due behind it; one store in step 5 instead of 6 cost 1.3 us of late run (59.04 against 57.76). Two repairs of different causes need not add, so each is tried with the other already in. Before two traces are compared, look how far apart they are ahead of the edit: offsets up to 0.96 us here, as large as some of the gains. And one trace shows one moment of the clock's fall; another execution of the same code can have it elsewhere.

## What the runs showed of the hardware

- The clock fell to half at gaps of 2.05 and 1.53 us on TensorE, not only behind 3.5 us as in the kernel before. The moment differed between profiled executions: at 92.0 us in the kernel after, at the end of its second gap, and at 89.1 in prepare_first, inside its first (which ended at 89.62). In before_no_fill it fell at 89.6 though its second gap was 0.50 us, as in the kernel before, which kept full clock until 94.2. So the second gap is not needed for the fall. Eight matmuls of 128 rows took 2.04 us at half and 1.06 at full.
- Half clock lasted 10.2 us in all six traces with early tiles and no fillers, and cost 1.2 (fill_gaps, net) to 1.5 us (all_346) in front of tiles on the path. In front of a pipeline that was filling anyway half clock cost 0.1 to 1.0 us (before_no_fill).
- From the issue of the last early store to its landing 3.63 us passed in the kernel after and 2.76 in fill_gaps; GpSimd stood 0.94 to 2.72 us for it in the five kernels of the table under weights_first.
- A 256 KB weight load landed after 3.6 us (median of nine; 3.78 on the chain) with a DMA share of 0.6 to 1.0, a gather of 65 KB after 1.8 (median).
